# Macaron block: the last key group of the last query tile computed with the probabilities as TensorE weights

### What is the reference?

```python
x = x + 0.5 * ffn(layernorm(x))     # x is 512 x 128 on each core
x = x + attn(layernorm(x))
x = x + 0.5 * ffn(layernorm(x))

# attn: 16 heads of 8, one K and one V for all heads, causal
att = softmax(where(causal, q @ k.T / sqrt(8), -inf))
y = (att @ v).reshape(512, 128)
return y @ Wc_proj

# ffn: inputs and weights rounded blockwise to FP4 (blocks of 16), then float32 matmuls
h = silu(fp4(x) @ fp4(w_gate).T) * (fp4(x) @ fp4(w_up).T)
return fp4(h) @ fp4(w_down).T
```

### What does the change do?

`PV` now ends with group 8 (`NG - 2`) for the last tile, and ScalarE copies it between the first and the second half of the exponentials of group 9. The new `last_values` multiplies that copy with the identity into `y` by query rows, and adds group 9 there with 16 matmuls whose weights are the probabilities (128 keys x 128 queries) and whose moving operand is V (128 x 32). `y` of the last tile goes to bank 7 in place of bank 5. VectorE divides `y` of the last tile ahead of the last step ("back") of the rounding of `h` tile 5, and TensorE's transpose of `h` tile 4 comes behind `last_values`.

```diff
         def post(i):
-            return PS[:, 7 if i < QT - 1 else 5, :]
+            return PS[:, 7, :]
 # ScalarE
             def copy_pv(i):
-                act.wait_ge(s_pv, LAST_GROUP[i] + 1)
+                act.wait_ge(s_pv, LAST_GROUP[i] + 1 if i < QT - 1 else NG - 1)
 ...
             exps(8, range(2, HG))
-            exps(9)
+            exps(9, range(2))
+            copy_pv(3)
+            exps(9, range(2, HG))
             nc.scalar.activation(spare[:, :], half[:, 0:1], ACT.Silu)
             magnitudes_h(5)
-            copy_pv(3)
             copy_hT(4)
 # VectorE
             quantize_x("scale", 4)
-            heads_of(("back", 5))
             quantize_x("rec", 4)
             y_normalize(3)
+            heads_of(("back", 5))
             for step in ("norm", "abs", "add"):
 # TensorE
                 elif n == 6:
-                    pe.wait_ge(s_pvc, QT)
+                    pe.wait_ge(s_attn, QT)
 ...
                     last = nc.tensor.matmul(PV[32 * hg:32 * hg + 32, :], V[:, kt, :], PR[:, u % PR_SLOTS, hg, :],
-                                            start=(kt == 0), stop=(kt == qt))
+                                            start=(kt == 0), stop=(kt == qt or u == NG - 2))
 ...
+            def last_values():
+                u, kt = NG - 1, GROUPS[NG - 1][1]
+                pe.wait_ge(s_pvc, QT)
+                pe.wait_ge(s_attn, QT - 1)
+                for j in range(HPG):
+                    nc.tensor.matmul(post(QT - 1)[:, j * P:(j + 1) * P], pvS[:, (QT - 1) % 2, j, :], ident[:, :], start=(j == 0), stop=False)
+                for hg in range(HG):
+                    pe.wait_ge(s_exp, u * HG + hg + 1)
+                    for j in range(HPG):
+                        y = post(QT - 1)[:, j * P + 32 * hg:j * P + 32 * hg + 32]
+                        last = nc.tensor.matmul(y, PR[:, u % PR_SLOTS, hg, j * P:(j + 1) * P], V[:, kt, :],
+                                                start=False, stop=(hg == HG - 1 and j == HPG - 1))
+                last.then_inc(s_yp, 1)
 ...
-            scores(9)
+            scores(9, first)
             values_weighted(8)
-            values_weighted(9)
+            scores(9, second)
+            last_values()
             h_transposed(4)
-            y_transposed(3)
             h_transposed(5)
```

### What did one profiled run look like?

One profiled execution on the slowest core, in us unless ns is written; L12 is line 12 of the kernel. 1 busy time (PEld: TensorE's weight loads), 2 busy tenths in 40 slices (PEclk: granted clock), 3 DMA queues, 4 the chain that ended last, 5 costly groups with the idle time before them and its releaser, 6 DMA issues.

```text
span 126.8 us, 2147 instructions; the slowest of 8 cores (124.2 to 126.8 us)
## 1 busy us (share of the span) xinstructions
PE 98.2 (77%) x564; PEld 50.6 (40%) x564; DVE 89.7 (71%) x245; ACT 50.7 (40%) x109; POOL 13.2 (10%) x26
## 2 busy tenths in 40 slices
PE   0591798779897879877699987797898876897572
PEld 0130454444636534443254435342334223643332
DVE  5088985869984814687888756787766968686850
ACT  4006352332505313600095632656876893013320
POOL 6309800000020020000000000010100020100000
PEclk9999658999999999999999999999999999999998
DMA  0998000000000262630000000000000000000000
GB/s 20 250 193 157 7 3 0 0 0 0 3 0 5 53 53 52 60 33 6 2 2 0 0 6 1 0 0 1 4 5 0 3 0 0 21 26 0 3 20 21
DMA packets 5371, 3.20 MB, mean 25 GB/s; under 512 B 752, under 2 KB 5360, under 8 KB 5360
## 3 DMA queue, kind: packets, MB, share of 16 engines
q1 hardware_dynamic: 4832, 2.81, 12.8%
q10 hardware_dynamic: 528, 0.26, 0.7%
HBM read 0.94 MB, written 0.26 MB: 9 GB/s over the span
## 4 chain that ended last, share of the span: by engine, by line
PE 49%; DVE 16%; issue 13%; ACT 11%; DMA 6%; SPq 1%; POOL 1%; DVEq 1%; ACTq 0%; POOLq 0%
PE PS L882 11%; DVE nmax L669 5%; PE PS L1018 5%; PE PS L905 4%; PE PS L1002 4%; DMA w_raw<-w_gate_up 4%; PE PS L906 3%; PE PS L1006 3%; PE PS L981 3%; PE PS L921 3%; ACT PR L409 2%; DMA Q<-n_part 2%; DVE h_round L558 2%; PE PS L975 2%; ACT hqT L382 2%
## 5 line engine op out<-in xcount | busy, mean ns | idle before, releaser
L882 PE MATMUL PS<-ident_bf 128*128 128x512 bf16 x110 | 31.4, 428 | 5.4 <-POOL ident_bf L318 4.6
L409 ACT ACTIVATE PR<-PS 128x512 f32<-128x512 f32 x40 | 21.7, 597 | 18.8 <-PE PS L1002 16.0
L669 DVE TENSOR_REDUCE nmax<-PS 128x2 f32<-128x1024 f32 (+3 forms) x22 | 24.5, 1125 | 6.7 <-PE PS L981 3.6
L882 PEld LDWEIGHTS PS<-ident_bf 128*128 128x128 bf16 x110 | 11.3, 106 | 18.4 <-issue 10.4
L305 POOL TENSOR_TENSOR rstd<-var,minus_half 128x1 f32<-128x1 f32 (+2 forms) x7 | 5.0, 709 | 95.5 <-DVE var L528 95.5
L1018 PE MATMUL PS<-PR,V 128*32 128x512 f32 x80 | 10.5, 604 | 0.0
L981 PE MATMUL PS<-K,Q 112*128 112x384 bf16 (+1 forms) x32 | 8.8, 297 | 0.0
L1002 PE MATMUL PS<-Q,K 114*128 114x512 bf16 x24 | 7.6, 378 | 1.3 <-DMA Q<-n_part 0.8
L905 PE MATMUL PS<-wT,xqT 128*128 128x352 f32 x16 | 6.4, 483 | 2.1 <-ACT xqT L370 2.0
L921 PE MATMUL PS<-wT,hqT 128*128 128x128 f32 x48 | 6.5, 281 | 1.8 <-ACT hqT L382 1.8
L979 PE MATMUL PS<-later_keys,ident_bf 128*128 128x128 bf16 x32 | 7.0, 220 | 0.6 <-DVE nmax L669 0.5
(11 more groups left out here) (127 smaller groups left out, 154.3 us busy)
## 6 DMA issues: line engine op xcount, KB each, us to landing
Q<-mask_row SPq DMA_DIRECT2D x1, 1024.0 KB, 8.5
Q<-q_part SPq DMA_DIRECT2D x12, 64.0 KB
w_raw<-w_gate_up SPq DMA_DIRECT2D x1, 320.0 KB, 4.5
X<-x ACTq DMA_DIRECT2D x1, 256.0 KB, 5.2
out<-X SPq DMA_DIRECT2D x4, 64.0 KB, 1.6
w_raw<-w_down SPq DMA_DIRECT2D x1, 176.0 KB, 5.1
Q<-n_part SPq DMA_DIRECT2D x8, 4.0 KB, 1.9
wproj<-wc_proj SPq DMA_DIRECT2D x1, 64.0 KB, 4.1
```

The lines of the kernel that those rows point to most:

```text
L409: nc.scalar.activation(PR[:, u % PR_SLOTS, hg, :], PS[:, st_bank(at), :], ACT.Exp, scale=SCALE).then_inc(s_exp, 1)
L669: nc.vector.tensor_reduce(to, scores, AX.X, ALU.max, negate=True).then_inc(s_smr, 1)
L882: nc.tensor.matmul(PS[:, bank, :].rearrange("p (n c) -> p n c", c=P), ident_bf[:, :], ident_bf[:, :].unsqueeze(1).to_broadcast([P, 4, P]), ...
```

### What were the times without the change?

| what | before |
|---|---|
| median of 3 runs | 128.44 us (128.03 to 130.07) |
| profiled execution, its own time | 128.37 us |
| its span, slowest core | 126.8 us (cores 124.2 to 126.8) |
| PE busy | 98.2 us (77%), 564 instructions |
| PEld (weight loads, beside PE) busy | 50.6 us (40%) |
| DVE busy | 89.7 us (71%), 245 instructions |
| ACT busy | 50.7 us (40%), 109 instructions |
| chain that ended last | PE 49%, DVE 16%, issue 13%, ACT 11%, DMA 6% |

### What was expected?

The prediction took the chain over `hq` of `h` tile 5, the projection and the down matmuls to bound the kernel; `hq` 1.5 us later gave 128.44 + 1.5, about 129.9 us, range 128.7 to 131.0.

### What happened to the run time?

Change in run time: +2.7%.

The changed kernel took 132.05 us (median; 131.44 to 132.94) against 128.30 us before in the same comparison: a ratio of 1.0273, 95% interval 1.0222 to 1.0324. It is slower by about 3.5 us by that ratio (the two medians lie 3.75 apart), and the forecast of 129.9 us (128.7 to 131.0) missed it. The profiled execution took 132.94 us; its span is 131.4 us on core 1, and 127.0 to 130.6 us on the others.

A forecast was written before the change was run, and what follows sets the result against it.

The forecast's parts named there:

- The chain runs over `hq`, not over `y`: Last-ending chain before the change: Silu table load, magnitude of `h` tile 5, `hq` at 105.55 us, projection at 107.66, down matmuls.
- The copy ahead of the last exponentials costs 0.6 us: ScalarE's 0.57 us copy, ahead of the Silu table load, puts that load and the magnitude about 0.6 us later.
- A pass takes 0.11 us whether it streams 32 columns or 128: In `last_values`: 40 passes with 128x128 weight loads, at about 0.11 us each, taken from the down matmuls.
- the rival of a 0.05 us pass: 32-column passes cost only some 0.05 us, `y` is early, about 128.2 us, not slower; no separate chance given.
- `hq` starts 1.5 us later: VectorE divides the late `y` first (some 0.6 us), so `hq` of tile 5 starts at about 107.1 us, not 105.55.
- the end of `y` move by 0.9 us: `y` of the last tile stands at about 106.4 us, against 105.54 before.
- the 4.4 summed up: TensorE's `last_values` after the copy: 20 float32 matmuls, taken as 40 passes, estimated at 4.4 us.
- Behind it each step waits for the one before, so nearly all of that reaches the end: From the projection (107.66 to about 109.2 us) onward, nearly all of the 1.5 us delay reaches the kernel's end.

### Why was the prediction wrong?

The main cause of the 3.5 us is in two parts. `hq` of `h` tile 5 (the rounded activations of that tile, for which TensorE's transposes and the matmuls behind them wait) starts 2.0 us later, because the copy delays the work ahead of it and VectorE divides the late `y` first; and TensorE's granted clock falls from 1.00 to 0.50 around the end of the new matmuls, which lengthens the steps after `hq` by 1.2 us on most cores and by up to 2.7 on the one that suffered most. The forecast had the first part at 1.5 us and not the second. (Starts without another mark are counted, on each core, from the start of the projection of the tile before, which the change leaves alone.)

- **The chain runs over `hq`, not over `y` (right for the kernel before).** The forecast saw that the end hung on the rounding of `h` tile 5 and that the matmuls saved lay off that chain. In the changed kernel `y` is itself on the chain, since VectorE takes it first; the forecast reckoned with that too.
- **The copy ahead of the last exponentials costs 0.6 us (right).** The magnitude of `h` tile 5 starts at 5.24 us on all cores, against 4.53 before: 0.71 us. This is read from the traces; no run moved the copy alone.
- **A pass takes 0.11 us whether it streams 32 columns or 128 (right).** The 32 passes took 3.51 us on the chain of a core at full clock, 0.110 each, and with V widened to 128 columns nearly the same (3.74 against 3.66 us in the timeline). So the rival of a 0.05 us pass was wrong. The Trainium skill's page "TensorE: Matmul & The Clock Gate", section "LDWEIGHTS (loading the stationary operand)", gives the time of a weight load as its columns over 1.2 in nanoseconds, so an estimate of 107 ns for 128 columns; the trace agrees.
- **`hq` starts 1.5 us later (mechanism right, mis-sized).** It measured 2.01 us (8.38 against 6.37). The forecast had the end of `y` move by 0.9 us; it moved by 1.35, as TensorE needed 4.88 us from the end of the copy in place of the 4.4 summed up: 0.24 until it began, 1.13 for the eight identity passes, 3.51 for the rest. With VectorE's old order alone put back, `hq` ahead of the division, `hq` started at 7.08 and the kernel took 129.68 us, 0.8% over before. So of the 2.01 us, 1.30 are the wait for `y` and its division, and 0.71 are the copy. This error alone would have left the time inside the range.
- **"Behind it each step waits for the one before, so nearly all of that reaches the end" (this step failed).** The delay did reach the end, but the steps were taken at their durations of before. From `hq` to the transpose of `x` tile 6, the next tile of the FFN, it was 4.39 us before and 5.6 to 7.1 after, with the 12 passes of the down matmuls at 1.85 to 2.77 us in place of 1.50. In that stretch the granted clock fell to 0.50, the level of 1.2 GHz, on all eight cores, where it had been 1.00 (2.4 GHz) before. With 128 columns in each of the same passes, and the same wait for `hq`, the clock stayed at 1.00, that stretch took 4.34 us again and the kernel took 130.60 us in place of 132.05. What it still lost, 2.2 us, is what its `hq` came later (8.57 against 6.37).

What brings the fall is shown only in part. Widening the passes kept the clock on all eight cores, so in the changed kernel the fall needs the passes to be narrow. It does not need the wait of about 1 us behind them: with that wait taken away (`hq` ahead of the division again) and the 32-column passes kept, the clock still fell on one core, and on core 1 of the changed kernel it fell before the passes had ended. But without the wait it held on the seven other cores, so the narrow passes did not bring it every time. And with the passes left out, so that TensorE waited 3.80 us for `hq`, it fell on all eight cores and the kernel took 131.03 us. What it is in the narrow passes that lets the clock fall stays open. The Trainium skill's page "TensorE: Matmul & The Clock Gate", Part 1, "What's actually happening", says that a gate lets a share of the pulses of a 2.4 GHz clock through, according to what TensorE did lately, and names two levels, 1.2 and 2.4 GHz. The two levels agree with the trace (0.50 and 1.00). In the trace the profile counted TensorE busy for 2.00 of 2.00 us during the narrow passes, right ahead of the fall, so the profile's busy share gave no warning of it.

### What carries over to other kernels?

A matmul with few moving columns and new weights each time can cost its weight load and not its columns: here a pass took 0.11 us with 32 columns as with 128. So swapping the operands made the last group dearer: its 16 matmuls took 3.51 us, where the kernel before spent about 1 us on the group's values and 0.63 us on the transposes. Count passes, not columns. After such a stretch look at the granted clock before summing later steps at their old durations: TensorE counted as fully busy here and still lost its clock, and streaming zero columns beside the useful ones kept it, at a cost of 0.2 us. And work that becomes ready later should not be put ahead of the work that the end hangs on: the late `y` and its division, put ahead of `hq`, made `hq` 1.30 us later.

### What did the runs show of the hardware that was not expected?

- Passes with 128x128 float32 weights took 3.66 us for 32 with 32 moving columns and 3.74 us with 128, and the granted clock behind them was 0.50 on eight of eight cores with the first and 1.00 on eight of eight with the second, the wait after them being alike (0.98 and 1.01 us).
- On core 1 of the changed kernel the clock fell while the 32-column passes were running, with TensorE counted busy for 2.00 of 2.00 us: those passes took 4.26 us there.
- The same instructions on two cores of one run ended with different clocks: with VectorE's old order, core 2 lost the clock and reached the end 1.2 us later than the other seven, counted from the projection of the tile before.
